# Weighting of the values ahead of the fourth score block of a step

### What is the reference?

```python
def attention(q, k, v):                       # per head: q, k, v of 1024 x 16
    attn = softmax(q @ k.T * scale, axis=keys)
    return attn @ v

x = x + layernorm(L0_attention(layernorm(x)))  # 16 key and value heads
x = x + layernorm(L0_experts(layernorm(x)))    # top 2 of 8 experts and 2 nulls
x = x + layernorm(L1_attention(layernorm(x)))  # 16 query heads, one key and value head
x = x + layernorm(L1_fourier(layernorm(x)))
```

### Which lines change?

The call of `weigh` moves from behind the loop over the four score blocks to the place ahead of the fourth block. What is weighted is the same: the step before, or in the first step of a half the last step of the half before. The fourth score block and the second half of the step's second score unit now come behind it in PE's order.

```diff
                 for side in range(2):
                     for kh in range(2):
+                        if side == kh == 1:
+                            if s >= 1 and on:
+                                weigh(r, s - 1)
+                            if s == 0 and 0 <= r - 1 < self.halves:
+                                weigh(r - 1, KT - 1)
                         if on:
                             scores(r, s, 2 * side + kh)
                         if units:
                             unit_half(r, *units[side], half, kh)
-                if s >= 1 and on:
-                    weigh(r, s - 1)
-                if s == 0 and 0 <= r - 1 < self.halves:
-                    weigh(r - 1, KT - 1)
                 if s == self.OUT_STEP and r > 0:
                     out_item(r)
```

### What did one profiled run look like?

One profiled execution on the slowest core, in us unless ns is written; L12 is line 12 of the kernel. 1 busy time (PEld: TensorE's weight loads), 2 busy tenths in 40 slices (PEclk: granted clock), 3 DMA queues, 4 the chain that ended last, 5 costly groups with the idle time before them and its releaser, 6 DMA issues.

```text
span 486.9 us, 6203 instructions; the slowest of 8 cores (481.3 to 486.9 us)
## 1 busy us (share of the span) xinstructions
PE 426.7 (88%) x2248; PEld 215.6 (44%) x2248; DVE 333.8 (69%) x533; ACT 269.6 (55%) x521; POOL 86.5 (18%) x159
## 2 busy tenths in 40 slices
PE   7698859799999999989978998999899999999982
PEld 3464623233333333333436776774366533333331
DVE  5578638698988888880115777774688688995443
ACT  2542337577777777779943243035310478777850
POOL 6233200000314040400123234134000000101111
PEclk9899969899999999999958899899999889999996
DMA  6116437593010110300020000000000000000000
GB/s 176 24 39 133 124 75 170 103 158 80 3 45 6 43 30 19 103 11 5 0 78 0 0 2 1 1 0 1 1 0 5 0 3 3 5 1 5 11 21 13
DMA packets 17023, 18.28 MB, mean 38 GB/s; under 512 B 6022, under 2 KB 12704, under 8 KB 16992
## 3 DMA queue, kind: packets, MB, share of 16 engines
q1 hardware_dynamic: 16768, 17.81, 15.6%
q10 hardware_dynamic: 224, 0.07, 0.1%
HBM read 12.48 MB, written 5.24 MB: 36 GB/s over the span
## 4 chain that ended last, share of the span: by engine, by line
PE 61%; DVE 12%; ACT 12%; DMA 7%; issue 4%; POOL 2%; SPq 2%; ACTq 0%; POOLq 0%; DVEq 0%
PE psum L907 17%; PE psum L931 16%; ACT scratch L865 8%; DVE minus_max L825 5%; PE psum L887 4%; PE psum L575 3%; PE psum L1206 3%; PE psum L1208 2%; PE psum L1207 2%; PE psum L661 2%; PE psum L1188 2%; DMA max_parts<-max_parts 2%; PE psum L898 1%; DMA x_res<-in_x 1%; DMA q_stack<-q_rows 1%
## 5 line engine op out<-in xcount | busy, mean ns | idle before, releaser
L825 DVE TENSOR_REDUCE minus_max<-psum 128x1 f32<-128x1024 f32 x192 | 225.8, 1219 | 47.6 <-PE psum L887 47.0
L865 ACT ACTIVATE scratch<-psum 128x512 f32<-128x512 f32 x384 | 199.4, 608 | 72.4 <-PE psum L931 72.0
L931 PE MATMUL psum<-q_stack,k_stack 50*128 50x512 f32 x256 | 93.1, 464 | 19.7 <-ACT scratch L865 9.5
L907 PE MATMUL psum<-scratch,v_blocks 128*32 128x512 f32 x768 | 106.4, 627 | 3.1 <-ACT scratch L865 1.4
L887 PE MATMUL psum<-k_stack,q_stack 48*128 48x512 f32 x256 | 94.1, 472 | 5.2 <-DVE k_stack L107 3.8
L931 PEld LDWEIGHTS psum<-q_stack,k_stack 50*128 50x128 f32 x256 | 42.2, 191 | 92.6 <-ACT scratch L865 67.4
L931 PE MATMUL psum<-k_stack 50*128 50x512 f32 x128 | 43.9, 462 | 4.4 <-ACT scratch L865 3.3
L887 PEld LDWEIGHTS psum<-k_stack,q_stack 48*128 48x128 f32 x256 | 40.8, 191 | 11.4 <-DVE minus_max L825 5.1
L887 PE MATMUL psum<-k_stack 48*128 48x512 f32 x128 | 44.2, 464 | 1.6 <-DVE k_stack L1584 1.1
L1413 DVE SCALAR_TENSOR_TENSOR scratch<-psum,v_blocks,scratch 128x256 f32<-128x256 f32 x64 | 27.1, 477 | 17.0 <-issue 9.8
L813 POOL TENSOR_TENSOR max_parts<-turned,zeros 128x32 fp32r<-128x32 f32 x12 | 3.0, 252 | 195.0 <-DVE turned L830 195.0
(11 more groups left out here) (169 smaller groups left out, 453.1 us busy)
## 6 DMA issues: line engine op xcount, KB each, us to landing
q_stack<-q_rows SPq DMA_DIRECT2D x14, 192.0 KB, 7.4
k_stack<-k_rows SPq DMA_DIRECT2D x18, 128.0 KB, 5.0
q_rows<-staging SPq DMA_DIRECT2D x9, 256.0 KB
expert_raw<-in_expert_w SPq DMA_DIRECT2D x8, 256.0 KB, 2.9
x_res<-in_x SPq DMA_DIRECT2D x4, 256.0 KB, 5.5
k_rows<-staging SPq DMA_DIRECT2D x4, 256.0 KB
scratch<-in_wq SPq DMA_DIRECT2D x1, 896.0 KB, 4.4
k_rows<-staging SPq DMA_DIRECT2D x4, 128.0 KB
```

Of the source, the lines that this page charges most:

```text
L825: dve.tensor_reduce(m.minus_max[:, par, unit:unit + 1], m.psum[:, bank:bank + 2, :], AX.XY, ALU.max, negate=True).then_inc(self.item_done, 1)
L865: act.activation(self.probs[s % self.P_SLOTS][:, h, :], m.psum[:, self.st_bank(r, i)[0], :], ACT.Exp, scale=SCALE).then_inc(self.exp_done, 1)
L907: ins = pe.matmul(m.psum[h * VW:(h + 1) * VW, self.PV_BANK, :], self.values(r, s, h), self.probs[s % self.P_SLOTS][:, h, :], start=(s == 0 ...
L931: pe.matmul(m.psum[:, bank, :], self.keys(rows, r, h // 2, slice(s * P, (s + 1) * P)), self.queries(rows, r, h // 2, slice(0, HQ)), start= ...
```

### What were the times without the change?

| | |
|---|---|
| time, median of 3 runs | 490.41 us |
| the profiled execution's own time | 488.7 us |
| its span on the slowest core | 486.9 us |
| PE busy | 426.7 us (88%) |
| VectorE (DVE) busy | 333.8 us (69%) |
| ScalarE (ACT) busy | 269.6 us (55%) |
| chain that ended last, PE's share | 61% |
| chain, DVE and ACT | 12% each |
| mean granted TensorE clock, cores 0 to 7 | 0.933 to 0.945 |

### Did it help?

Change in run time: +13.6%.

The changed kernel takes 561.8 us (median of 4 runs, 556.48 to 567.08) against 490.26 us before: the ratio is 1.1359, with a 95% interval of 1.1303 to 1.1416. In its profiled run the eight spans lie between 544.3 and 555.7 us, with a mean granted clock (share of TensorE's full speed) of 0.881 to 0.910 (before: 481.3 to 486.9 us, 0.933 to 0.945).

A forecast was written before the change was run, and what follows sets the result against it. The prediction took a new loop through the split second score unit, weighting and reduction to bound 74 steps at 3.20 us against 2.67: 490.4 + 39 - 1.5 = 528 us, range 517 to 536.

The forecast's parts named there:

- The direction: For the whole kernel: the change makes it slower, chance 0.93, against faster 0.05 and within 0.3% 0.02.
- - 1.5: In early steps that wait for loads, a little of the added time is hidden: an estimate of 1 to 2 us.
- leaving PE's clock as it was: Over the whole kernel, the sum had no term for a changed PE clock, so 0 us was added for it.
- the new loop: In 74 steps with scores and units: reduction end, first half, weighting, second half, reduction; 3.20 us against 2.67, 39 us in all.
- second half until its result 0.48: In each step with units, the second score unit's second half, behind the weighting, takes 0.48 us until its result.
- The 22 steps without units hardly change: In the 22 of 96 steps without score units, the change adds hardly any time; no term in the sum.
- The way to the other side: If the second unit's first half found its bank free early, VectorE would set 2.45 us steps: 474 us; chance of faster 0.05.
- a loop of four engines: Where the change acts, the four engines form a loop of 2.67 us per step before it, with VectorE busy 2.36 us.

### Why was the prediction wrong?

The prediction was 528 us, in a range of 517 to 536. The kernel took 561.8 us. The direction and the main mechanism held, one term was a little too small, one sentence was false, and one cost was not in the sum at all: the time that PE spends at half clock. With the loop at its measured size alone, the sum would have been 490.4 + 44 - 1.5 = 533 us, inside the range; the step that failed is leaving PE's clock as it was.

- **The main cause is the new loop, and it was named.** The weighting now stands between the two halves of the second score unit, the two matmuls whose result VectorE reduces to a maximum; the first half waits for the reduction of the step before, and this step's reduction waits for the second half behind the weighting. A kernel that put the fourth score block back to its old place and left only the unit split took 536.3 us against 488.75, 47.6 us more, at a step of 3.24 us (2.67 before the change). A kernel that kept the weighting early and moved the whole unit behind it had a step of 2.61 us again, and eight steps (one half of an attention) took 23.1 to 23.3 us. It still needed 527.4 us (ratio 1.0761), with PE waits of 0.60 and 0.69 us in each half that the kernel before did not have at this length and 90 us at half clock per core on average: the loop is the largest cost, but not the only one, and the costs of the two orders do not simply add up.
- **Its size was a little low.** The prediction gave 3.20 us a step; 3.27 were measured. The term that was mis-sized is "second half until its result 0.48": from the start of the second half to the start of the reduction it is 0.56. The duration of the matmul is not yet the handover to VectorE. That makes 74 x 0.59 = 44 us, by the change of eight steps from 22.06 to 26.78 us, instead of 39.
- **What was missing is PE's clock.** The sum assumed the clock of before. A core now spends 117 us at half clock on average, where it spent 57. In one run of one kernel (weighting early, unit whole), a core with 113 us of it was 19.2 us longer than one with 57, 0.34 us for each microsecond; a fit over all 64 core spans of the eight kernels gives 0.33. So 60 x 0.33 = 20 us. Together with the loop that is 64 of the 68 us by which the mean span grew (484.1 to 551.8); the last 4 us are about what the new order costs at full clock in the steps without units, some 3 us, and what the two longer waits at the end of the units add, 0.8 to 0.9 us each (an estimate from the traces). The metric takes the slowest core, and the clock differs from core to core, which adds a little to the metric.
- **Where the clock fell is shown in part.** At the end of an attention's units PE waits 1.35 us for the last reduction; before the change it waited 0.5 to 0.6 us there, and the clock held. In the changed kernel's trace this wait comes 16 times (8 cores, 2 attentions), and within some 2 us of it the clock was at half 11 times. With matmuls put into that wait and into one for a copy, it was so 0 times in 16, and the kernel took 548.3 us; in the first attention the clock then fell behind the next wait, 1.2 to 2.0 us for a transfer. Other stretches at half clock, at the start of the first attention and, on some cores, among the units of the second, were not traced to one wait.
- **How long it stayed low depends on the order of the weighting.** With the fourth block back in its old place and the unit still split, the clock fell behind the same wait, 1.32 us, 13 times in 16, but came back after 3.4 to 10.2 us; in the changed kernel it took 3.4 to 51.2 us, five times 51 us in the second attention. So half-clock time is 70 us there and 117 us here, and at 0.33 that is 16 of the some 19 us by which the changed kernel's loss (66.6 us by its ratio) exceeds the 47.6 us of that kernel.
- **"The 22 steps without units hardly change" was wrong.** These are the steps at an attention's end, where no maxima are left to compute. At full clock it nearly holds, at some 3 us in all. But the new order in these steps alone gave 503.7 us (ratio 1.028, 13.7 us more than before): the early weighting waits 1.2 us for the copy of the weighted values in the second step of the last half, and the clock fell behind 7 of 16 such waits. Once it is low, the new order has steps of 3.34 us with PE waiting 0.26 us for an exponential in each, while the old order at half clock took 3.02 us without a wait (both in the first attention). That these waits are why the clock came back later, after up to 51 us and not up to 10, is likely but not tested alone.
- **The way to the other side did not open.** The case for a faster kernel was that the first half of the second unit might find its bank free early. In most steps it did not: PE waited for the reduction ahead of it in 57 waits, 10.0 us in total, against 5 waits of 1.0 us before.
- **One reading was loose and did no harm.** The old step of 2.67 us was called a loop of four engines. In the trace of before it closes through PE and ScalarE alone: 1.24 us from the first block past its exponential to the fourth block, 0.43 to the weighting, 1.00 to the next first block; VectorE stood idle for 0.31 us of each step. The sum took the 2.67 us from the trace either way.

### What carries over to other kernels?

Before moving an operation in an in-order queue, look at what it comes to stand between: a producer in two parts whose buffer is freed by its own consumer makes a loop, and everything between the parts goes into every turn of it. Price a loop from start to start of the instructions, since the handover to the next engine is longer than the instruction's own duration (here 0.56 against 0.49 us). And where a change makes PE wait longer anywhere, read the granted clock of the stretch behind that wait, for each core: here a clock lost behind a wait of 1.35 us was gone for 3.4 to 51.2 us, and a kernel with another order of the steps behind such a wait had it back within 10.2 us.

### What did the runs show of the hardware?

The granted clock had two levels in all these stretches, 1.00 and 0.50 (2.4 and 1.2 GHz; a window with a value between them holds a change), and the weighting took 1.07 us at one and 1.94 us at the other. The Trainium skill, page "TensorE: Matmul & The Clock Gate", section "What's actually happening", says that the default state is throttled and that activity releases the throttle; the trace agrees in kind, with 0.50 behind a wait of 1.35 us and 1.00 through the same place once the wait held matmuls. Not expected was how long the low level stayed, up to 51.2 us: in the changed kernel's window from 276 to 282 us the profile has PE busy for 6.00 of 6.00 us and the clock still at 0.50. Nor was it expected that cores with the same program differ so much: 501.5 and 520.7 us in one run.
